# A routing stage with x and its tables loaded in another order, the first normalisation on ScalarE, and unread wide matmuls on TensorE

**Trace summary.** The page is one execution under the profiler, slowest core; times in us unless marked ns, Lnnn a source line. Parts: engine busy times, 40 slices in busy tenths (PEclk is TensorE's granted clock), DMA queues, the critical chain, the costliest instruction groups (busy, mean ns, idle before and its releaser), DMA issues.

```text
span 2887.4 us, 51320 instructions
## 1 busy us (share of the span) xinstructions
PE 2815.5 (98%) x17542; PEld 1579.7 (55%) x17542; DVE 2294.9 (79%) x2612; ACT 1467.3 (51%) x1844; POOL 2406.5 (83%) x1201
## 2 busy tenths in 40 slices
PE   7998999899999999999999999999999999999998
PEld 6444555455555555555555555555555555555554
DVE  7557788878888887788878888888888888888885
ACT  1577788564444444444444444444444444444443
POOL 2753444389999999999999999999999999999996
PEclk9999999899999999999999999999999999999999
DMA  9777777721112111112111211111111211121100
GB/s 364 284 285 242 249 252 245 247 58 32 52 29 55 34 50 40 45 33 51 39 46 32 52 38 47 36 48 42 43 42 42 47 38 47 38 49 35 48 12 24
DMA packets 132928, 252.17 MB, mean 87 GB/s; under 512 B 17177, under 2 KB 71321, under 8 KB 126754
## 3 DMA queue, kind: packets, MB, share of 16 engines
q1 hardware_dynamic: 124194, 221.29, 25.2%
q0 software_dynamic: 6144, 16.79, 1.9%
q10 hardware_dynamic: 2304, 10.49, 0.9%
HBM read 131.05 MB, written 117.44 MB: 86 GB/s over the span
## 4 chain that ended last, share of the span: by engine, by line
PE 92%; DVE 2%; ACT 2%; issue 2%; DMA 1%; SPq 0%; POOL 0%; ACTq 0%; DVEq 0%; POOLq 0%
PE s_bank L1034 30%; PE s_bank L1015 25%; PE a_bank L999 8%; PE s_bank L1021 8%; PE s_bank L1072 4%; PE s_bank L720 4%; PE a_bank L705 3%; PE s_bank L546 2%; PE s_bank L736 2%; PE s_bank L1046 2%; PE s_bank L526 1%; DMA y_rows<-work 1%; DVE maxes L1138 1%; ACT probs L1110 1%; ACT acc L1116 1%
## 5 line engine op out<-in xcount | busy, mean ns | idle before, releaser
L1274 POOL TENSOR_TENSOR sums<-sums,probs 128x1024 f32<-128x1024 f32 x699 | 1771.6, 2534 | 67.0 <-POOL sums L1274 0.9
L1138 DVE TENSOR_REDUCE maxes<-a_bank 128x2 f32<-128x1024 f32 x1024 | 1203.1, 1226 | 142.8 <-PE a_bank L999 142.6
L1110 ACT ACTIVATE probs<-s_bank 128x1024 f32<-128x1024 f32 x1024 | 1050.4, 1027 | 202.3 <-PE s_bank L1021 93.5
L1034 PE MATMUL s_bank<-probs,v_sb 128*64 128x512 f32 x4096 | 925.1, 594 | 0.3 <-ACT probs L1110 0.3
L1034 PEld LDWEIGHTS s_bank<-probs,v_sb 128*64 128x64 f32 x4096 | 286.3, 137 | 509.0 <-issue 478.4
L1120 ACT ACTIVATE o_raw<-s_bank 128x512 f32<-128x512 f32 x64 | 38.3, 598 | 1000.5 <-PE s_bank L1034 1000.5
L1021 PE MATMUL s_bank<-row_max,ones_row 64*128 64x512 f32 x2048 | 405.9, 391 | 0.0
L810 POOL TENSOR_TENSOR by_sin<-turned,sin_sb 128x512 f32<-128x512 f32 x128 | 163.0, 1274 | 215.0 <-ACT turned L751 214.2
L1015 PE MATMUL s_bank<-q_hl,k_first 64*128 64x512 f32 x2304 | 336.9, 397 | 1.5 <-ACT o_raw L1120 1.4
L1015 PE MATMUL s_bank<-q_hl,k_second 64*128 64x512 f32 x2304 | 335.6, 396 | 2.0 <-ACT probs L1110 1.9
L1015 PEld LDWEIGHTS s_bank<-q_hl,k_first 64*128 64x128 f32 x2304 | 193.6, 185 | 84.9 <-ACT probs L1110 60.9
(11 more groups left out here) (127 smaller groups left out, 2938.5 us busy)
## 6 DMA issues: line engine op xcount, KB each, us to landing
qk_scratch<-hi SPq DMA_DIRECT2D x128, 256.0 KB, 2.2
qk_scratch<-lo SPq DMA_DIRECT2D x128, 256.0 KB, 2.1
q_hl<-qk_scratch SPq DMA_DIRECT2D x192, 128.0 KB, 2.6
v_scratch<-v_half SPq DMA_DIRECT2D x16, 1024.0 KB, 4.6
k_first<-qk_scratch SPq DMA_DIRECT2D x32, 512.0 KB, 7.7
v_sb<-v_scratch SPq DMA_DIRECT2D x64, 256.0 KB, 11.4
k_second<-qk_scratch SPq DMA_DIRECT2D x32, 512.0 KB, 8.8
slot_rows<-zeros ACTq DMA_DIRECT2D x16, 640.0 KB, 10.3
```

Of the source, the lines that this page charges most:

```text
L1034: mm = nc.tensor.matmul(own(c, 0)[DH * u:DH * (u + 1), 0, :], v_sb[w][:, u, s, :], probs[:, 2 * s + u, :], start=(s == 0), stop=(s == KT - 1))
L1110: nc.scalar.activation(probs[:, 2 * s:2 * s + 2, :], own(c, s)[:, :, :], ACT.Exp, scale=SCALE).then_inc(exp_done, 1)
L1138: nc.vector.tensor_reduce(maxes[:, :, s // 4, s % 4:s % 4 + 1], a_bank[s % 2][:, :, :], AX.X, ALU.max).then_inc(max_done, 1)
L1274: nc.gpsimd.tensor_tensor(total[:, :, :], probs[:, 0:2, :] if n == 1 else total[:, :, :], term, ALU.add).then_inc(add_done, 1)
```

**Old kernel.**

- median of 3 runs: 2889.39 us (2885.75 to 2890.43)
- profiled execution, its own time: 2889.58 us
- its span in the profile: 2887.4 us
- busy in the span: TensorE 2815.5 us (98%), VectorE 2294.9 us (79%), ScalarE 1467.3 us (51%), GpSimd 2406.5 us (83%)
- chain that ended last: TensorE 92%, VectorE 2%, ScalarE 2%, no wait shown 2%, transfers 1%

**Task.**

```python
def _layernorm(x, axis=-1, eps=1e-05):
    m = jnp.mean(x, axis=axis, keepdims=True)
    v = jnp.var(x, axis=axis, keepdims=True)
    return (x - m) / jnp.sqrt(v + eps)

x = L0_attn_x                                  # (2, 2048, 256), float32
xn = _layernorm(x, axis=-1)
x = x + attention(xn, ...) + experts(xn, ...)

# inside attention (16 heads of 64): a second normalisation, then two latents of 128
h = (x - mu) * jax.lax.rsqrt(var + LN_EPS) * ln_scale + ln_bias
c_q = h @ w_down_q.T
c_kv = h @ w_down_kv.T
v = (c_kv @ w_up_v.T)...                       # q, k with rotary positions, softmax, output projection

# inside experts (16, each 256 -> 2 x 256 -> 256)
logits = flat @ router_w
top_vals, top_idx = jax.lax.top_k(logits, 2)
routing_weights = jax.nn.softmax(top_vals, axis=-1)
gate, up = jnp.split(flat @ w_gate_up[e], 2, axis=-1)
expert_out = (silu(gate) * up) @ w_down[e]     # weighted and summed over the two experts of a token
```

**Patch.** SyncE's loads come in another order: x chunks 0 to 2 with the identity between them, then the router and the iota table, and the other tables between or behind the later chunks; each group of tables has a semaphore of its own, and TensorE waits for the down-projection weights only ahead of the first latents. The first normalisation, x * rstd - mean * rstd, is done by ScalarE activations with a scale and a bias, for which VectorE makes the small table shift1; ScalarE issues the clears of a chunk behind its normalisation and behind the copies of the chunk before. TensorE makes 13 additional products of the identity with 128 x 512 of xn_all into a PSUM bank, whose result nobody reads, 1, 0, 4, 3, 2, 2 and 1 of them behind the work of chunks 0 to 6. Left out below: the declarations of three semaphores and of the table shift1.

```diff
     SCATTERS_BEFORE = [4, 14]
     VN = 2 * CT
     PICKS = 6
+    BUSY = [1, 0, 4, 3, 2, 2, 1]
     QUARTER = 4
     DOWN_BEHIND = [2, 4, 6]
     ZEROS = 5
...
 
             load(0)
             sp.dma_start(ident[:, :], identity).then_inc(ident_in, 16)
-            sp.dma_start(scale_sb[:, :], ln_scale).then_inc(ident_in, 16)
-            sp.dma_start(bias_sb[:, :], ln_bias).then_inc(ident_in, 16)
             load(1)
-            sp.dma_start(router_sb[:, :, :], router.rearrange("(k p) e -> p k e", p=P)).then_inc(weights_in, 16)
-            sp.dma_start(iota_sb[:, :], iota).then_inc(weights_in, 16)
             load(2)
+            sp.dma_start(router_sb[:, :, :], router.rearrange("(k p) e -> p k e", p=P)).then_inc(router_in, 16)
+            sp.dma_start(iota_sb[:, :], iota).then_inc(router_in, 16)
+            load(3)
+            sp.dma_start(scale_sb[:, :], ln_scale).then_inc(scales_in, 16)
+            sp.dma_start(bias_sb[:, :], ln_bias).then_inc(scales_in, 16)
+            sp.dma_start(earlier_sb[:, :], earlier).then_inc(weights_in, 16)
+            load(4)
             sp.dma_start(wdq_sb[:, :, :], wdq.rearrange("(k p) c -> p k c", p=P)).then_inc(weights_in, 16)
             sp.dma_start(wdkv_sb[:, :, :], wdkv.rearrange("(k p) c -> p k c", p=P)).then_inc(weights_in, 16)
+            load(5)
             sp.dma_start(wuv_sb[:, :], wuv).then_inc(weights_in, 16)
-            sp.dma_start(earlier_sb[:, :], earlier).then_inc(weights_in, 16)
-            for n in range(3, CHUNKS):
+            for n in range(6, CHUNKS):
                 load(n)
             sp.dma_start(qk_first[:, :, :], w_qk[0]).then_inc(ahead_in, 16)
             for n in range(CHUNKS):
...
                 dve.wait_ge(norm1, CT * (n + 1))
                 statistics(n, xn_all[:, tiles(n), :], moments2, var_eps2, small2)
 
-            def normalise1(n):
+            def shift(n):
 
                 dve.wait_ge(rstd1_set, n + 1)
-                for j in range(CT):
-                    t = CT * n + j
-                    nc.vector.tensor_scalar(xn_all[:, t, :], xn_all[:, t, :], moments1[:, t, 0:1], rstd1[:, t:t + 1],
-                                            ALU.subtract, ALU.mult).then_inc(norm1, 1)
+                nc.vector.scalar_tensor_tensor(shift1[:, tiles(n)], moments1[:, tiles(n), 0], -1.0, rstd1[:, tiles(n)], ALU.mult, ALU.mult
+                                               ).then_inc(shift1_set, 1)
 
             def normalise2(n):
 
...
             for n in range(CHUNKS):
                 if n + 1 < CHUNKS:
                     statistics1(n + 1)
-                if n == 0:
-                    dve.wait_ge(ident_in, 48)
-                normalise1(n)
+                shift(n)
                 if n == 1:
-                    dve.wait_ge(weights_in, 16 * 6)
+                    dve.wait_ge(router_in, 32)
                 if n > 1:
                     pick(n - 2)
                 if n == 2:
...
                 if n == 4:
                     statistics2(1)
                 if n == 5:
+                    dve.wait_ge(scales_in, 32)
                     scale_and_shift(0)
                 if n == 6:
                     normalise2(1)
...
             def clear(n):
                 act.dma_start(slot_rows.rearrange("(m p t) d -> m p (t d)", p=P, t=ZEROS)[n], zeros[:, :]).then_inc(cleared, 16)
 
+            def normalise1(n):
+
+                act.wait_ge(shift1_set, n + 1)
+                for t in range(CT * n, CT * (n + 1)):
+                    nc.scalar.activation(xn_all[:, t, :], xn_all[:, t, :], ACT.Identity, bias=shift1[:, t:t + 1], scale=rstd1[:, t:t + 1]
+                                         ).then_inc(norm1, 1)
+
             def turn_out(n):
 
                 need(act, routed, n - 1)
...
                                              ).then_inc(v_out, 1)
 
             act.wait_ge(zeros_set, 1)
+            nc.scalar.activation(ratio[:, 0:1], zeros[:, 0:1], ACT.Identity)
             for n in range(CHUNKS):
+                normalise1(n)
+                if n > 0:
+                    turn_out(n - 1)
                 clear(2 * n)
                 clear(2 * n + 1)
-                turn_out(n)
+            turn_out(CHUNKS - 1)
             latents(0, 0)
             act.wait_ge(gap_set, CHUNKS)
             nc.scalar.activation(ratio[:, :], gap[:, :], ACT.Exp).then_inc(ratio_set, 1)
...
                         mm = nc.tensor.transpose(banks[k][:, j * P:(j + 1) * P], src[:, j, k * P:(k + 1) * P], ident[:, :])
                     mm.then_inc(turned, 1)
 
+            def keep_busy(count):
+
+                for _ in range(count):
+                    nc.tensor.matmul(v_bank[0][:, :], ident[:, :], xn_all[:, 0:2, :].rearrange("p t d -> p (t d)"), start=True, stop=True)
+
             def turn1(n):
                 turn(n, xn_all[:, tiles(n), :], norm1, evac_x, t_bank[0:2], turned1)
 
...
                         nc.tensor.matmul(v_bank[j % 2][:, :], cT[:, 1, CH * n + j * P:CH * n + (j + 1) * P],
                                          wuv_sb[:, half * CH:(half + 1) * CH], start=True, stop=True).then_inc(v_done, 1)
 
-            pe.wait_ge(ident_in, 48)
+            pe.wait_ge(ident_in, 16)
             for n in range(CHUNKS):
                 turn1(n)
                 if n == 1:
-                    pe.wait_ge(weights_in, 16 * 6)
+                    pe.wait_ge(router_in, 32)
                 if n > 0:
                     router_logits(n - 1)
                 if n == 4:
                     turn2(0)
                 if n == 7:
                     turn2(1)
+                if n < len(BUSY):
+                    keep_busy(BUSY[n])
             router_logits(CHUNKS - 1)
+            pe.wait_ge(weights_in, 16 * 4)
             latents(0, 0)
             count_choices()
             pe.wait_ge(routed_out, CHUNKS)
```

More of the change, by code:

```diff
@@ L126, in phase_norm @@
         minus_half = m.sb("minus_half", [P, TILES])
+        shift1 = m.sb("shift1", [P, TILES])
         logits = m.sb("logits", [P, CT, E])
@@ L149, in phase_norm @@
         ident_in = m.sem("ident_in")
+        scales_in = m.sem("scales_in")
+        router_in = m.sem("router_in")
         weights_in = m.sem("weights_in")
@@ L160, in phase_norm @@
         rstd1_set = m.sem("rstd1_set")
+        shift1_set = m.sem("shift1_set")
         rstd2_set = m.sem("rstd2_set")
```

**Forecast.** Routing was taken as bound by VectorE first, then TensorE, with transfers already full at 425 GB/s. Scatters starting 14 us earlier gave 2889.4 - 14 = 2875.4 us; predicted 2875.5 us, range 2866 to 2886 us.

**Effect.** Run time stayed within half a per cent, down by 0.14%.

| | before | changed |
|---|---|---|
| median of the timed runs (20 each) | 2886.40 us (2881.87 to 2891.75) | 2882.24 us (2877.19 to 2889.48) |
| ratio to before, 95% interval | | 0.9986 (0.998 to 0.9993) |
| profiled execution, its own time | 2889.58 us | 2881.20 us |
| its span in the profile | 2887.4 us | 2879.1 us |
| TensorE busy in the span | 2815.5 us | 2810.9 us |

The kernel is 4.2 us faster by the medians, with an interval of about 2 to 5.8 us. The two profiled executions lie 8.3 us apart in span: the one of the kernel before took 3.2 us more than its median of 20, the one of the changed kernel 1.0 us less than its own. Three executions of the later sessions (two of the kernel before, one of a variant) took 3,570 us or more and are left out of every median and ratio.

The account below looks back on a forecast made before the run.

Parts of the forecast that it names:

- The likeliest class: Whole kernel: faster by over 0.2%, given 0.80; within 0.2% was given 0.13 and slower 0.07.
- routing ran at half pace: TensorE in routing: four wide matmuls took 3.76 us at 65 us, 1.88 us at 71 us after wide work.
- slots at 59 us, 19 us earlier: End of routing: last pick near 52 us, slots near 59 us instead of about 78.2 us.
- 11 us from VectorE: Routing: eight normalisation blocks of 1.38 us move from VectorE, which paces first, to ScalarE, which idles there.
- 12 us of products: TensorE in routing: 13 added products cost about 12 us at full pace, 24 at half, but should halve transposes and logits.
- clears at 64 us: Before the scatters: full transfers end the clears near 64 us instead of 67; scatters start there, 14 us earlier than 78.5.
- nothing behind changes: Phases behind routing stay as they are, so the 14 us gained at the scatters carries through to the total.
- the strongest way to the other side: TensorE in routing: full pace not held, products cost 1.9 us each, slots about 10 us later, 2899 us; slower had 0.07.

**Why the prediction was right in its direction and range, and three times too large in its sum.**

The forecast was 2875.5 us, 14 us faster, with a range of 2866 to 2886 us. Measured were 2882.24 us, 4.2 us faster than 2886.40 us, a ratio of 0.9986 (0.998 to 0.9993). The direction and the range held. The likeliest class, faster by over 0.2%, did not: 0.14% lies within 0.2%. That the range held says little: the forecast started from 2889.39 us, a median of three, and its upper end of 2886 us lies within half a microsecond of what the kernel before takes over 20 runs.

**The main cause of the gain is TensorE's pace, and the added products make it.** The forecast said that routing ran at half pace and that wide work would bring the full pace. That held for a large part of the stage: a block of 16 logits instructions took 3.43 us before and 1.86 us in the stretches of the changed kernel at a clock of 1.00. With the products removed from the changed kernel, the granted clock stood at 0.50 from 20 to 67.7 us although TensorE was busy 26.8 of 30 us (30 to 60 us), and the time was that of before, 1.0001 (0.9992 to 1.001). With the products alone added to the kernel before, the time was 0.9986 of before (0.9976 to 0.9997), the same ratio as for the whole change. With the products and the new order of loads, but the normalisation on VectorE, it was 0.9992 (0.9983 to 1.0001), which is neither clearly a gain nor clearly less than the whole change's. The new order of loads and the normalisation on ScalarE gave nothing in time that these runs can show; together, without the products, they moved the end of the routing stage from 168.4 to 166.4 us.

The Trainium skill ("TensorE: Matmul & The Clock Gate", The HAM clock gate) says of the engine that the default state is throttled and that activity releases the throttle, between 1.2 and 2.4 GHz. The trace agrees on the two levels, 0.50 and 1.00. Activity alone did not hold the clock up here, and there the measurement decides: without the products, transposes and logits reached 1.00 at 16.5 us, lost it at 20 us, and stayed at 0.50 while TensorE was busy 26.8 of 30 us.

**The step that failed first: slots at 59 us, 19 us earlier.** They came at 68.8 us, 9.4 us earlier. The forecast took 11 us from VectorE, and TensorE would no longer pace the stage: 12 us of products and half of the 47.1 us of logits and transposes make about 36 us. But the products took 16.9 us of TensorE's time, while logits and transposes fell only to 28.8 us: the sum in the first 66 us went from 47.1 to 45.7 us. Of the products, 9.7 us stood in the chain that ended last, ahead of the stage's own work; and the clock fell back to 0.50 from 21 to 27.6 and from 48 to 51.5 us. VectorE's freed time became waiting: 10.7 us for the logits, against 6.7 us before. With the products but VectorE keeping its normalisation and the loads in their old order, a run in which the clock mostly held had 0.7 us of such waits and slots at 71.3 us. Putting the normalisation back on VectorE in the changed kernel gave slots at 71.4 us. So the 11 us were worth 2.6 us against one execution of the changed kernel (slots at 68.8 us) and 0.8 us against another (70.6 us).

**The second: clears at 64 us.** The forecast let them set the start of the scatters. That was so in one of two executions of the changed kernel: SyncE passed its wait at 70.0 us, behind the slots, and 2.7 us later than before instead of 3 us earlier. In the other, the slots came last, at 70.6 us. The clears were not issued later. The last of them goes out 5 us earlier than before, as the timelines of ScalarE's queue show, first the kernel before, then the changed one:

```profile
52.23 0.87 ACTq L407 DMA_DIRECT2D slot_rows<-zeros  x2
```

```profile
47.10 0.49 ACTq L412 DMA_DIRECT2D slot_rows<-zeros  x1
```

It took 22.9 us to land instead of 14.7. The sine and cosine tables are issued earlier too (at 49.0 instead of 55.3 us and at 56.2 instead of 65.5 us, as the cosine table waits for the last logits) and join the same full traffic (425 GB/s). Whether they hold the clears up stays open: the changed kernel with the normalisation back on VectorE issued the cosine table at 58.8 us and passed the wait at 67.4 us, while a run of the kernel before with only the products issued it at 58.9 us and passed at 70.0 us. Issuing the same clears in the first half of the stage put SyncE past its wait at 60.5 us, the scatters 0.3 us behind the slots instead of 2.1 us, and the end of the stage 1.9 us earlier, with the slots unmoved. So it is shown that late clears held the scatters of that execution back by 1.8 us; of the 1.9 us at the end, 0.9 us are the length of one transfer, which varies. The Trainium skill ("DMA: Bandwidth & Descriptors", Specifications) gives a fabric ceiling of 435 GB/s. The trace agrees: the full traffic, 425 GB/s, lies just below it.

**The third: nothing behind changes.** The last store of values started 8.4 us earlier and took 7.39 us instead of 5.54, so 6.6 us of the stage's gain were left at its end (6.1 us in the other execution of the changed kernel). This is the size that the trace carries into the experts' phase, where the forecast had 14 us.

**What was the strongest way to the other side came in part.** It said that the products might not hold the full pace and would then cost 10 us of slots. With the products alone, one run lost the clock at about 49 us for 20 us and had its slots at 78.5 us, no earlier than before (78.2 us), and another run of the same kernel had them at 71.3 us. The changed kernel, seen twice, had 68.8 and 70.6 us. The loss was of the gain, not beyond it.

The Trainium skill ("TensorE: Matmul & The Clock Gate", The HAM clock gate) calls the ramp to full pace run-variable. The trace agrees for the ramp: in the two runs of the kernel with the products alone the clock rose at 18.4 and at 17.5 us. The 7.2 us between their slots go with a later fall, at 49 us in one and at 58 us in the other.

**From 6.6 us in the trace to 4.2 us in time.** The profiled pair differs by 8.3 us in span, 4.2 us more than the medians, since the one execution was 3.2 us slower than its kernel's median and the other 1.0 us faster. Of the 8.3 us, 6.6 us stand at the end of routing and 1.7 us come later, in phases that were not changed. Those phases, from the landing of that store to the end, took 2719.0 us before and 2717.3 us in the changed kernel (span less the landing), and from about 2713.7 to 2720.1 us over all profiled kernels: a spread as large as the stage's gain. The timed medians fold in runs whose clock and later phases no profile shows. How often the changed kernel loses its clock for long, and whether that explains the remaining 2.4 us, stays open; 6.6 us lie just outside the interval of 2 to 5.8 us.

**What to carry to other kernels.**

Before an engine is relieved, sum up the work of the engine that works beside it over the whole stage: most of the 11 us taken from VectorE became waits, as TensorE's sum stayed at 46 us. Work that only holds the clock has to be weighed against what it gives back (16.9 us for 18.3 us here), and against how much of it stands ahead of the stage's own work (9.7 us here; other numbers and places of the products were not tried). Its clock has to be read in more than one execution. When a stage gets shorter, ask which transfer now ends last: here clears that had been in time became the last wait in one of two executions, and issuing them earlier brought the first scatter 1.8 us forward.

**What the runs showed of the hardware that was not expected.**

- A granted clock of 1.00 is not always a measured one. Before, the view of stretches reads 1.00 up to 70 us while a block of logits took 3.44 us:

```profile
51.97 3.44 PE L516 MATMUL s_bank<-router_sb,cos_sb 128*128 128x16 f32 x16
```

With the products removed, the same block took 3.43 us at a recorded 0.50. So read the clock of a stretch beside the duration of a known instruction, and doubt a 1.00 that stands ahead of the first recorded change.
- The clock fell while TensorE was busy without a gap. In the changed kernel it fell at 21 us, in a stretch of transposes and logits alone, and was back at 1.00 at 27.6 us, behind wide products:

```profile
17.15 1.90 PE L537 MATMUL s_bank<-router_sb,cos_sb 128*128 128x16 f32 x16
18.90 1.07 PE L517 MATMUL a_bank<-ident,xn_all 128*128 128x128 f32 x8
19.80 2.67 PE L537 MATMUL s_bank<-router_sb,cos_sb 128*128 128x16 f32 x16
22.31 6.24 PE L523 MATMUL s_bank<-xn_all,ident 128*128 128x512 f32 x8
```

- The fall of the clock was not set by the program alone: with the products added to the kernel before, one run fell to 0.50 for 20 us at 49 us, the other stayed at 1.00 to 58 us. Both were busy for 2.80 us from 45 to 50 us.
